# A two-layer attention and expert kernel: norm, expert slices and routing of the first layer moved into and across the last attention tile

### What does this kernel compute?

```python
attn = attn.transpose(0, 2, 1, 3).reshape(B, S, Hq * hd)
hidden = hidden + attn @ o_w.T
h2 = rmsnorm(hidden, ffn_norm_w)
...
tok = h2.reshape(T, D)
probs = jax.nn.softmax(tok @ gate_w.T, axis=-1)
topv, topi = jax.lax.top_k(probs, TOP_K)
topw = topv / (jnp.sum(topv, axis=-1, keepdims=True) + 1e-09)
combine = jnp.zeros((T, E), tok.dtype).at[jnp.arange(T)[:, None], topi].set(topw)
eg = jnp.einsum('td,eid->eti', tok, wg)
eu = jnp.einsum('td,eid->eti', tok, wu)
eo = jnp.einsum('eti,edi->etd', jax.nn.silu(eg) * eu, wd)
moe_out = jnp.einsum('te,etd->td', combine, eo).reshape(B, S, D)
return hidden + moe_out
```

### What was edited?

The norm's transposes (turn_h) of tiles 0 to 3 now run inside the output projections of the attention loop, and ScalarE alone takes them out of PSUM there. The rounded and residual parts of those tiles and of the first three expert slices are formed in the loop too. Their f32 form (h2) lives in another buffer, so that buffer's clearing moves from the first step to the expert part. Both stretches of filler transposes (keep_warm) are gone. Two expert units (moe_up 0 and 1) run before and after the last tile's pv0, in other PSUM banks. The routing is done for tiles 0 to 3, 4 and 5, 6 and 7, instead of 0 to 6 and 7, and the turn of the first chunk's combine weights stands inside the last output projection. The first down products follow after three units instead of four.

```diff
-        h2 = h2_.rearrange("p (m n) -> p m n", m=DK)
+        h2 = bd[:].rearrange("p r a b c -> p (r a b c)")[:, 0:DK * TOK].rearrange("p (m n) -> p m n", m=DK)
...
+        COMB_BANK = (6, 3)
+        H_BANK = (5, 5, 5, 5, 5, 6, 2, 2)
+        ROUTED = (slice(0, CT), slice(CT, EARLY - 1), slice(EARLY - 1, TILES))
+
+        def up_banks(n):
+            return ((0, 1), (2, 4))[n] if n < 2 else (4 + 2 * (n % 2), 5 + 2 * (n % 2))
+
...
+            for t in range(TILES):
+                stats0(t)
+                if t >= 2:
+                    rstd_h(t - 2)
+                if t >= CT:
+                    h2_lo(t - CT)
+                    if t < CT + SS:
+                        up_lo(t - CT)
...
+                if n == SS + CT:
+                    pool.wait_ge(s_glog, TILES)
+                    G.memset(bd[:], 0.0).then_inc(s_bd_zero, 1)
...
+            def take_h(t):
+                s = slice(t * P, (t + 1) * P)
+                act.wait_ge(s_hnT, t + 1)
+                for dst in (h2, act_hi):
+                    for m in range(DK):
+                        ins = A(dst[:, m, s], ps[:, H_BANK[t], m * P:(m + 1) * P], ACT.Copy, scale=c_("fnw", m))
+                ins.then_inc(s_h2_hi, 1)
+
...
+                    if k == 0 and t >= CT:
+                        take_h(t - CT)
+                    if k == 2 and CT <= t < CT + SS:
+                        slice_hi(t - CT, t - CT, 4)
...
-                    h2_hi(0)
-                    h2_hi(1)
+                    h2_hi(4)
+                    h2_hi(5)
                     act.wait_ge(s_proj0, NPROJ * TILES)
-                    slice_hi(0, 0, 4)
                     down_part_hi(0)
...
+            gate(0)
+            gate(1)
+            down_part_hi(1)
+            down_part_hi(2)
+            take_combT(0)
             square_h(EARLY)
-            take_combT(0)
-            gate(0)
+            gate(2)
+            hidden_hi(0)
             norm_h(EARLY)
-            gate(1)
+            hidden_hi(1)
             h2_hi(EARLY)
-            route_exp(slice(EARLY, TILES), 2)
-            gate(2)
...
+            route_shift(0)
+            route_probs(0)
+            route_shift(1)
+            route_pick(0)
+            gated_up(0)
+            gated_up(1)
+            route_probs(1)
+            route_pick(1)
...
+            weigh_hi(0)
+            weigh_hi(1)
+            weigh_lo(0)
+            gated_up(2)
+            to_h2(EARLY)
+            weigh_lo(1)
+            weigh(2)
+            route_shift(2)
+            route_probs(2)
+            route_pick(2)
+            for n in range(3, NM):
+                gated_up(n)
                 weigh_hi(n)
...
+            def turn_h(t):
+
+                pe.wait_ge(s_hn_ready, t + 1)
+                if 1 <= t <= CT:
+                    pe.wait_ge(s_h2_hi, t)
+                if t == EARLY:
+                    pe.wait_ge(s_sg_ready, 2)
+                for m in range(DK):
+                    last = nc.tensor.transpose(ps[:, H_BANK[t], m * P:(m + 1) * P], hn[:, t, m * P:(m + 1) * P], ident)
+                last.then_inc(s_hnT, 1)
+
...
+            def moe_up(n):
+                m, c = MOE[n]
+                s = slice(c * BANK, (c + 1) * BANK)
+                if c == 0:
+                    pe.wait_ge(s_slice_lo, m + 1)
+                if m == 0:
+                    pe.wait_ge(s_h2_ready, CT * (c + 1))
+                if n == 1:
+                    pe.wait_ge(s_h2_f32, 3)
+                if n == 2:
+                    pe.wait_ge(s_hu_ready, 2)
+                if n == 3:
+                    pe.wait_ge(s_combT_ready, 1)
+                if n >= 4:
+                    pe.wait_ge(s_sg_ready, n - 1)
+                g, u = up_banks(n)
+                split_mm(ps[:, g, :], halves(parts_of(m, m), 0, s)).then_inc(s_moe_g, 1)
+                if n == 1:
+                    pe.wait_ge(s_pv0_copied, BT * (TILES - 1) + 1)
+                if n == 3:
+                    pe.wait_ge(s_hid_attn, TILES)
+                if n >= 4:
+                    pe.wait_ge(s_hu_ready, n - 1)
+                if n == 4:
+                    turn_comb(1)
+                split_mm(ps[:, u, :], halves(parts_of(m, m), DK, s)).then_inc(s_moe_u, 1)
+
+            def turn_comb(c):
+                pe.wait_ge(s_comb, (1, len(ROUTED))[c])
+                for t in range(CT):
+                    nc.tensor.transpose(ps[0:NE, COMB_BANK[c], t * P:(t + 1) * P], rt[:, 9, c * CT + t, :],
+                                        ident).then_inc(s_combT_psum, 1)
+
...
+                    if h == 1 and t + 1 >= CT and t + 1 < TILES:
+                        turn_h(t + 1 - CT)
+                    if t == TILES - 1 and h == 6:
+                        turn_comb(0)
...
-                    for t in range(3):
-                        turn_h(t)
-                    keep_warm(16, 5)
-                    for t in range(3, 5):
-                        turn_h(t)
-                    for t in range(2):
+                    turn_h(4)
+                    turn_h(5)
+                    for t in range(CT):
                         logits0(t)
-                    keep_warm(8, 5)
+                    moe_up(0)
+                    turn_h(6)
+                    logits0(4)
+                    logits0(5)
...
                     pv0(s - 1)
                     if s == TILES:
-                        logits0(2)
-                        for t in range(5, EARLY):
-                            turn_h(t)
-                        for t in range(3, EARLY):
-                            logits0(t)
+                        moe_up(1)
...
-            turn_comb(0)
-            for n in range(NM + 2):
+            moe_up(2)
+            moe_down(0)
+            turn_h(EARLY)
+            moe_down(1)
+            pe.wait_ge(s_gsh, 2)
+            logits0(EARLY - 1)
+            logits0(EARLY)
+            moe_up(3)
+            moe_down(2)
+            moe_up(4)
+            for n in range(5, NM + 2):
                 if n < NM:
                     moe_up(n)
-                if n == 1:
-                    logits0(EARLY)
-                if n == 3:
-                    turn_comb(1)
-                    moe_down(0)
-                if n >= 3:
-                    moe_down(n - 2)
+                moe_down(n - 2)
```

More of the change, by code:

```diff
@@ L555, in rstd_h @@
                 inv_root(stat[:, 24 + t:25 + t], stat[:, 16 + t:17 + t], 1, 1.0 / D, 1e-6, s_frstd)
[L557 to L563, removed]
             def h2_lo(t):
@@ L578, in down_part_lo @@
                                 ALU.subtract).then_inc(s_down_lo, 1)
+            for t in range(TILES):
[6 more added lines that the diff above has]
+                        up_lo(t - CT)
             rstd_h(EARLY - 1)
-            h2_lo(0)
-            h2_lo(1)
-            up_lo(0)
+            h2_lo(4)
+            h2_lo(5)
             down_part_lo(0)
[L585 to L589, removed]
+            h2_lo(6)
+            down_part_lo(1)
+            down_part_lo(2)
             rstd_h(EARLY)
@@ L732, in take_proj @@
                     square(src[:, h * DH:(h + 1) * DH], DH, ssq[:, t % 2, at + h:at + h + 1])
[L734 to L744, removed]
             def square_h(t):
@@ L755, in h2_hi, with route_exp, take_qkT @@
                 s = slice(t * P, (t + 1) * P)
-                act.wait_ge(s_h2_f32, t + 1)
+                act.wait_ge(s_h2_f32, t - CT + 1)
                 A(act_hi[:, :, s], h2[:, :, s], ACT.Copy).then_inc(s_h2_hi, 1)
-            def route_exp(g, count):
+            def take_h(t):
[5 more added lines that the diff above has]
+                ins.then_inc(s_h2_hi, 1)
+            def route_exp(i):
+                g, count = ROUTED[i], i + 1
                 act.wait_ge(s_gsh, count)
                 A(rt[:, 2, g], rt[:, 1, g], ACT.Exp).then_inc(s_gexp, 1)
+            def take_qkT(t):
+                if t >= 1:
+                    act.wait_ge(s_s0, t)
+                for k in range(QK):
+                    f = QK * t + k
+                    act.wait_ge(s_qkT_in_psum, f + 1)
+                    A(qkT[:, k * BANK:(k + 1) * BANK], ps[:, QK_BANK[k], :], ACT.Copy).then_inc(s_qkT_copied, 1)
+                    if k == 0 and t >= CT:
+                        take_h(t - CT)
+                    if k == 2 and CT <= t < CT + SS:
+                        slice_hi(t - CT, t - CT, 4)
+                    if k == 3 and t + 1 < TILES:
+                        take_y(t + 1)
+                if t + 1 < TILES:
+                    square_y(t + 1)
             def take_pv0(t):
@@ L807, in _ @@
                     norm_h(s - 3)
-            h2_hi(2)
+            h2_hi(6)
+            route_exp(0)
             take_pv0(TILES - 1)
-            for t in range(3, EARLY):
[L812 to L816, removed]
+            route_exp(1)
             def hidden_hi(n):
@@ L828, in gate @@
                     act.wait_ge(s_hu_ready, n - 1)
```

(77 more changed lines are left out.)

### What did one profiled run look like?

The page is one execution under the profiler, slowest core; times in us unless marked ns, Lnnn a source line. Parts: engine busy times, 40 slices in busy tenths (PEclk is TensorE's granted clock), DMA queues, the critical chain, the costliest instruction groups (busy, mean ns, idle before and its releaser), DMA issues.

```text
span 629.4 us, 13410 instructions
## 1 busy us (share of the span) xinstructions
PE 594.1 (94%) x5474; PEld 499.7 (79%) x5474; DVE 377.3 (60%) x668; ACT 344.0 (55%) x864; POOL 210.6 (33%) x222
## 2 busy tenths in 40 slices
PE   3679999999999999999998999999999999999997
PEld 1568888888888788888887888888788887788875
DVE  2589787778877667786755252352615276683553
ACT  2495688668876554553446454455445455555430
POOL 0566342544344603453334040122313026432000
PEclk9588999999999999999999999999999999999999
DMA  8551000000000039445100130102120001210023
GB/s 274 199 218 60 2 2 3 3 2 1 3 2 2 28 111 290 126 139 176 40 0 22 49 101 2 33 10 93 35 68 1 2 0 36 69 33 1 0 70 133
DMA packets 13676, 38.35 MB, mean 61 GB/s; under 512 B 2320, under 2 KB 3856, under 8 KB 13008
## 3 DMA queue, kind: packets, MB, share of 16 engines
q1 hardware_dynamic: 13376, 36.46, 17.8%
q10 hardware_dynamic: 240, 1.05, 0.6%
HBM read 36.39 MB, written 1.11 MB: 60 GB/s over the span
## 4 chain that ended last, share of the span: by engine, by line
PE 80%; DVE 9%; ACT 6%; DMA 2%; issue 2%; POOL 1%; SPq 0%; DVEq 0%; ACTq 0%
PE ps L1532 19%; PE ps L1533 18%; PE ps L1534 18%; PE ps L1650 8%; PE ps L1839 4%; PE ps L1609 2%; PE ps L2025 2%; DMA xT<-in_x_T 2%; ACT hid L697 2%; PE ps L1639 1%; PE ps L1827 1%; PE ps L1627 1%; DVE strm_lo L1364 1%; ACT strm_hi L927 1%; PE ps L1561 1%
## 5 line engine op out<-in xcount | busy, mean ns | idle before, releaser
L517 POOL TENSOR_TENSOR w_lo<-raw_w,w_hi 128x1024 fp32r<-128x1024 f32 x24 | 58.6, 2458 | 161.9 <-ACT w_hi L666 139.6
L1364 DVE SCALAR_TENSOR_TENSOR strm_lo<-ps,col,strm_hi 128x512 fp32r<-128x512 f32 x32 | 24.0, 750 | 104.3 <-ACT strm_hi L927 103.4
L1532 PE MATMUL ps<-w_hi,act_hi 128*128 128x512 f32 x160 | 66.3, 414 | 4.9 <-ACT junk L659 3.3
L912 ACT ACTIVATE work<-ps,col 128x512 f32<-128x512 f32 x64 | 43.9, 689 | 44.6 <-PE ps L1534 44.6
L1532 PE MATMUL ps<-act_hi,w_hi 128*128 128x512 f32 x160 | 63.5, 397 | 3.1 <-ACT work L912 2.3
L1533 PE MATMUL ps<-w_lo,act_hi 128*128 128x512 f32 x160 | 63.9, 399 | 0.0
L1534 PE MATMUL ps<-w_hi,act_lo 128*128 128x512 f32 x160 | 63.7, 398 | 0.0
L1534 PE MATMUL ps<-act_hi,w_lo 128*128 128x512 f32 x160 | 62.4, 390 | 0.0
L1533 PE MATMUL ps<-act_lo,w_hi 128*128 128x512 f32 x160 | 62.4, 390 | 0.0
L1650 PE MATMUL ps<-raw_w,xT 128*128 128x256 f32 x256 | 61.3, 380 | 0.0
L1650 PEld LDWEIGHTS ps<-raw_w,xT 128*128 128x128 f32 x256 | 46.3, 190 | 5.3
(11 more groups left out here) (201 smaller groups left out, 1435.3 us busy)
## 6 DMA issues: line engine op xcount, KB each, us to landing
raw_w<-in_w_attn SPq DMA_DIRECT2D x20, 512.0 KB, 3.7
raw_s<-in_w_moe SPq DMA_DIRECT2D x11, 384.0 KB, 5.9
work<-comb_dram SPq DMA_DIRECT2D x21, 128.0 KB, 2.9
raw_w<-in_w_qkv SPq DMA_DIRECT2D x4, 512.0 KB, 12.3
raw_w<-in_w_o SPq DMA_DIRECT2D x1, 2048.0 KB, 7.7
work<-comb_dram SPq DMA_DIRECT2D x8, 256.0 KB, 4.9
raw_s<-in_w_ffn SPq DMA_DIRECT2D x8, 256.0 KB, 2.8
bd<-in_w_ada SPq DMA_DIRECT2D x1, 1536.0 KB, 6.5
```

The lines of the kernel that those rows point to most:

```text
L517: G.tensor_tensor(flat(w_lo[:, slot]), raw, flat(f32(w_hi[:, slot])), ALU.subtract).then_inc(s_piece_lo, 1)
L912: A(dst[:, h * BANK:(h + 1) * BANK], src, ACT.Identity, bias=c_(b, 4 * j + h)).then_inc(s_q1_copied, 1)
L1364: V.scalar_tensor_tensor(flat(strm_lo[:, n % SS]), ps[:, 4 + n % 2, :], c_("bv", 4 * UNITS[u][0] + h), flat(f32(strm_hi[:, n % SS])), ALU. ...
L1532: mm(dst, ah, bh, start=start and i == 0, stop=False, **flags)
```

### How fast was the old version?

| quantity | value |
| --- | --- |
| time, median of 3 runs | 633.84 us (633.71 to 634.53) |
| profiled execution, its time | 631.51 us |
| its span | 629.4 us |
| TensorE matmuls busy | 594.1 us, 94% of the span |
| TensorE in the chain that ended last | 80% |
| VectorE, ScalarE, GpSimd busy | 377.3, 344.0, 210.6 us |
| combine weights read back (128 KB each), issue to landing | 2.9 us, median |

### Faster or slower?

New time over old: 1.0063, so slower.

The kernel after the change took 637.28 us (median of 5 runs, 635.16 to 641.20) against 633.84 us before: 1.0063 times as long, 95% interval 1.0040 to 1.0085. It is slower: by 3.4 us between the two medians, by about 4 us by that ratio, which is not the quotient of the medians. The profiled execution took 635.16 us, its span is 633.4 us.

What follows compares the result with a forecast made beforehand. It took TensorE as the limit in the attention loop, but not between last scores and first expert unit; 4.5 - 2.3 + 0.3 - 0.3 = 2.2 us gained, rounded up to 2.6, gave 631.2 us, range 628.8 to 633.6.

Steps and rivals of the forecast that it cites:

- Gain on TensorE's path: Between last scores and first expert unit: fillers and waits of 2.08, 1.70 and 0.74 us go, 4.5 us in all.
- Nothing comes back from the loop but 0.3 us: Attention loop: ScalarE gains some 1.7 us per tile, which should fit its gaps; 0.3 us left as loss.
- First units: First down products: TensorE waits near 1 us for unit 0's combine weights, another 1 to 1.5 us at the second step.
- the prediction's sum: Whole change: 4.5 - 2.3 + 0.3 - 0.3 = 2.2 us gained, rounded up to 2.6 us.
- the trip of the combine weights through DRAM: Ahead of unit 0's down product: 5.7 us from turn to landing, then an estimated 2.3 us to the residual.
- The other side: Loop's delayed q/k copies and new VectorE, ScalarE orders: TensorE waits over 5 us, ending near 635.5 us; chance of slower 0.08.

### Why was the prediction wrong?

**The main cause.** TensorE reaches the second chunk of tokens sooner after the change, and that chunk's combine weights are turned (transposed, ahead of their way through DRAM) later: 34.2 us after the start of the last scores instead of 30.8 us (233.35 - 199.13 against 229.56 - 198.75). They still have to go through DRAM and back. So TensorE stands 3.9 us ahead of the first down product that needs them, and its granted clock then falls to 0.50 (1.2 GHz) for 6 us, which costs another 2.8 us. The two together turn a lead of 2.8 us into a lag of 4.1 us. With only that turn and ScalarE's copy of it put 5.5 us sooner (two tiles weighted with other tiles' weights), and everything else of the change kept, the stop and the half clock were gone, no other came in their place, and the kernel took 628.58 us beside 635.02 us for the kernel before, 0.9898 times as long (0.9854 to 0.9941). From the last scores to the next layer's first transpose its trace has 108.69 us, against 115.64 us after the change and 111.94 us before.

**Gain on TensorE's path: 4.5 us from the fillers and two waits.** Held about. The matmuls of the probabilities with the values and the first turn lost their waits, and the last output projection ended only 1.3 us later (218.02 against 216.76 us) with two units' up products, 5.5 us of work, already done: a lead of 4.2 us.

**Nothing comes back from the loop but 0.3 us.** Held. From the first scores to the last, the loop took 144.7 instead of 143.5 us; eight transposes of about 0.11 us moved into it explain 0.9 us of the 1.2, which leaves 0.3 us.

**First units: a wait near 1 us for unit 0's weights, 1 to 1.5 us ahead of unit 1's down product.** Held roughly: 1.52 and 1.12 us. At unit 5, before the long stop, TensorE was 2.8 us ahead on the timeline, 2.0 us when counted from the first scores; the prediction's sum was 2.2 us.

**The step that failed.** The prediction's sum ended with these two waits. It priced the trip of the combine weights through DRAM for the first chunk only and put the second chunk's at nothing, as if that had room to spare. It had 1.1 us: before the change VectorE ended unit 3's residual at 239.58 us (238.89 + 0.69) and TensorE came for it at 240.72 us. The change used that up from both sides. Counted from the start of the last scores, TensorE came for it 3.0 us sooner (38.9 instead of 42.0 us) and the turn came 3.4 us later. The way from the turn to the residual became 1.5 us shorter (8.5 instead of 10.0 us), since ScalarE took the turned weights 0.7 instead of 2.3 us after the turn; so 3.0 + 3.4 - 1.5 - 1.1 leaves, to 0.1 us, the stop of 3.9 us.

Why the turn came later, the new order of TensorE's program shows. The logits of tile 7 now stand, with tile 6's, behind the down product of unit 1 and its 1.12 us stop: 27.7 instead of 24.9 us after the last scores. That is 2.8 of the 3.4 us. From there the last routing part, now two tiles, takes 5.0 instead of 4.6 us to its end (231.86 us). The turn then stands in the middle of unit 4, 1.5 us after its weights were ready; before it was 1.3 us. With only the turn and its copy put 1.5 us sooner the stop was 2.30 instead of 3.90 us and the clock from 242 to 248 us 0.74 instead of 0.50; the time, 635.43 us, can't be told from that after the change.

**The other side.** The prediction's rival was a loss of over 5 us by slower q and k copies in the loop and new orders on VectorE and ScalarE, ending near 635.5 us at a chance of 8 in 100. The size was near, but by luck: the loop took only 1.2 us more, TensorE was still ahead behind it, and what turned the lead into a loss was a stop that the rival did not name. The half clock behind a stop was in no term, although the fillers that the change removed bear the name keep_warm in the program. With the stop filled by 35 transposes the clock stayed at 1.00 and the stretch from the last scores to the next layer fell from 115.6 to 113.5 us, while the time (636.08 us) did not fall clear of the spread. The page "TensorE: Matmul & The Clock Gate" of the Trainium skill, section "What's actually happening", says that a hardware block sets the clock by "how busy the PE has been recently"; by that rule standing lowers the clock and filler holds it, and the two traces agree (0.50 and 1.00).

**A deadline behind the deadline.** With the second chunk's first three units weighted with the first chunk's columns, which had long landed, the 3.9 us stop went, and so did the half clock in the profiled execution. The stretch lost 4.5 of the 6.8 us expected, since unit 6 then waited 2.03 us for weights issued behind four loads of 512 KB. The time stayed at 637.01 us: three of ten executions took about 631 us and seven 635.69 to 640.86 us at a lower mean clock; in which place, no run shows. With those loads also issued ahead of the second chunk's weights unit 6 did not wait, and the kernel took 628.55 us (four executions, 628.40 to 629.72 us).

**What stays open.** In the kernel with the second turn sooner, 2.0 of the 6.4 us gained against before are seen in the profiled execution, from the first scores to the next layer. The rest goes with a higher mean clock in the unprofiled executions (0.981 against a median of 0.974), and what raises it is not shown. Part of the spread lies outside the changed work. In the eight traces the first scores start between 54.4 and 57.1 us, after a stretch partly at a lower clock. The part from the next layer's first transpose to the end takes 318.6 to 318.7 us in four of them, the kernels before and after among these, and 319.9 to 320.9 us in the other four, whose clock fell near 600 us. Whether the kernel before loses its clock in some executions at the same narrow place, where it had 1.1 us to spare, no run here shows.

### What carries over to other kernels?

When TensorE is made to run ahead, look up every later value with a long trip of its own (here routing, transpose, DRAM and back) and subtract: how much sooner it will be asked for, and how much later it will now be made. The slack that counts is that of the next such value, not of the one being moved, and it is read as the gap between the end of its last producer and the start of its consumer in the trace before. Here a stop of 3.9 us cost 2.8 us more at half clock, so filler work is only to be removed where nothing else will stop TensorE instead. And one wait removed alone can uncover the next one: a time that does not fall is no proof that the wait was harmless, and the trace has to be read again.

### What did the runs show of the hardware?

- After a stop of 3.90 us the granted clock was 0.50 from 242 to 248 us; after 4.10 and 2.30 us it was 0.72 and 0.74 over windows of 6 us that hold the end of the stop; after 2.03 us it stayed at 1.00 in the one profiled execution. With matmuls in place of the stop it stayed at 1.00 under the same transfers.
- The write of 16 KB of weights to DRAM and the wait for its end took 1.47 us (234.64 to 236.11 us), and the first two read-backs, of 128 KB each, let VectorE start 3.71 us after they began to be issued. The page "DMA: Bandwidth & Descriptors" of the Trainium skill, section "Anatomy of one DMA — SWDGE (gpsimd) path", fits a fixed cost of about 2.0 us for each transfer issued by GpSimd; this write, issued by SyncE, was below that and the read above.
- The spread between executions of one kernel went with the mean clock: for the kernel with the first chunk's columns, 631.02 us at 0.985 and 640.43 us at 0.971.
- A short stop was followed by a lower clock in some traces and not in others: TensorE stood 0.31 us ahead of the router product of the second layer (about 598 us) both before the change and in the kernel with the second turn 5.5 us sooner, and the granted clock from 600 to 604 us was 1.00 in the first and 0.66 in the second.
